# Sparse attention: the mask on GpSimd, late heads of the next tile on VectorE, a score kept for two tiles

**Profiler page.** How to read it: one execution, slowest core, us unless ns; L and a number is a source line. 1 busy time by engine, 2 the same in 40 slices (tenths; PEclk the granted TensorE clock), 3 DMA queues, 4 the chain that set the end, 5 groups by cost and what they waited for, 6 DMA issues and landing times. The chain is left out here.

```text
span 2280.6 us, 27515 instructions
## 1 busy us (share of the span) xinstructions
PE 1561.8 (68%) x6887; PEld 1090.1 (48%) x6887; DVE 1618.9 (71%) x4121; ACT 1082.0 (47%) x1608; POOL 923.6 (40%) x773
## 2 busy tenths in 40 slices
PE   3779963858574995557237788857677888867481
PEld 3357751324432774355135556536455665554450
DVE  5327847476621784777976999998559999966688
ACT  2315643553231663225215778846247787743261
POOL 1555760140055576205524354433134544512163
PEclk9979986879687998768679999988889999988595
DMA  7212316000012232100000000000000000000001
GB/s 270 111 63 82 100 56 241 1 0 0 1 38 79 66 99 67 61 1 1 0 37 1 0 0 0 0 0 0 1 1 0 0 0 0 0 0 1 1 0 37
DMA packets 36380, 80.68 MB, mean 35 GB/s; under 512 B 13264, under 2 KB 17360, under 8 KB 35664
## 3 DMA queue, kind: packets, MB, share of 16 engines
q1 hardware_dynamic: 25936, 56.61, 7.0%
q0 software_dynamic: 9216, 19.02, 2.6%
q10 hardware_dynamic: 1152, 4.19, 0.5%
HBM read 39.64 MB, written 40.14 MB: 35 GB/s over the span
## 5 line engine op out<-in xcount | busy, mean ns | idle before, releaser
L2553 PE MATMUL ea_p_s<-e_ikt,ea_iqs 128*128 128x512 f32 x1024 | 283.4, 419 | 53.8 <-ACT ea_relu L2628 46.6
L2628 ACT ACTIVATE ea_relu<-ea_p_s 128x1024 f32<-128x1024 f32 x256 | 251.2, 1027 | 92.6 <-PE ea_p_s L2553 85.4
L2499 POOL TENSOR_TENSOR ea_relu<-ea_relu,e_tiebreak 128x1024 f32<-128x1024 f32 x64 | 150.7, 2375 | 252.5 <-ACT ea_relu L2634 252.5
L2553 PEld LDWEIGHTS ea_p_s<-e_ikt,ea_iqs 128*128 128x128 f32 x1024 | 183.6, 191 | 137.5 <-ACT ea_relu L2628 79.7
L2714 DVE MAX8 ea_cand<-ea_score 128x8 f32<-128x64 f32 x1024 | 180.9, 264 | 7.7 <-DVE ea_score L2707 7.7
L2506 POOL TENSOR_TENSOR ea_relu<-ea_relu 128x1024 f32<-128x1024 f32 x64 | 150.4, 2372 | 0.6 <-ACT ea_relu L2634 0.6
L2559 PE MATMUL ea_p_l<-e_kt,ea_qs 128*128 128x512 f32 x256 | 123.2, 605 | 39.8 <-DVE g_x L2777 39.8
L2634 ACT ACTIVATE ea_relu<-ea_relu,ea_first_weights 128x1024 f32<-128x1024 f32 x128 | 140.0, 1149 | 0.2 <-POOL ea_first_weights L2489 0.2
L2573 PE MATMUL ea_p_l<-ea_probt,e_v 128*128 128x128 f32 x1024 | 126.8, 284 | 7.4 <-ACT ea_probt L2645 7.4
L2567 PE MATMUL ea_p_l<-g_ident,ea_prob 128*128 128x128 f32 x512 | 74.2, 307 | 83.3 <-ACT ea_prob L2638 83.3
L2573 PEld LDWEIGHTS ea_p_l<-ea_probt,e_v 128*128 128x128 f32 x1024 | 121.3, 198 | 18.2 <-ACT ea_probt L2645 17.9
(11 more groups left out here) (712 smaller groups left out, 4357.0 us busy)
## 6 DMA issues: line engine op xcount, KB each, us to landing
x_slots<-early_zeros SPq DMA_DIRECT2D x16, 650.0 KB, 7.0
y_rows<-early_zeros SPq DMA_DIRECT2D x16, 512.0 KB, 7.9
ae_rows<-x_slots SPq DMA_DIRECT2D x8, 650.0 KB, 5.5
ce_rows<-x_slots SPq DMA_DIRECT2D x8, 650.0 KB, 5.3
ae_weights<-w_top SPq DMA_DIRECT2D x16, 256.0 KB, 2.9
ce_weights<-w_top SPq DMA_DIRECT2D x16, 256.0 KB, 2.8
af_w1t<-w1t_top SPq DMA_DIRECT2D x1, 2048.0 KB, 8.7
af_w<-w_top SPq DMA_DIRECT2D x1, 2048.0 KB, 13.7
```

The lines of the kernel that those rows point to most:

```text
L2499: nc.gpsimd.tensor_tensor(part, part, tiebreak[:, half * HALF:(half + 1) * HALF], ALU.add).then_inc(pooled.sem, 1)
L2553: last = nc.tensor.matmul(p_s[:, k % 2, c * GROUP:(c + 1) * GROUP], iqs[:, h, :], ikt[:, part, at:at + GROUP], start=(part == 0), stop=(pa ...
L2628: nc.scalar.activation(relu[:, k, :], p_s[:, k % 2, :], ACT.Relu).then_inc(rectified.sem, 1)
```

**Starting point.**

| | before |
|---|---|
| median of 3 executions | 2282.61 us (2280.46 to 2282.95) |
| profiled execution | 2282.45 us, span 2280.6 us |
| TensorE granted clock, mean of the span | 0.862 |
| busy share of the span: PE, DVE, ACT, POOL | 68%, 71%, 47%, 40% |
| 1700 to 2020 us, in the second batch's tiles: PE, DVE, ACT, POOL busy | 259.6, 292.0, 239.5, 160.4 of 320 us; granted clock 0.99 |
| ACT rectifies one unit (128x1024), weighs one unit | 1027 ns, 1149 ns |
| ACT exponential of one tile (128x2048) | 2001 ns |
| PE score matmul, 128x512, x1024 | 419 ns |
| DVE compare that makes the mask (128x2048) | 1275 ns median |
| POOL add of two units (128x1024) | 2372 ns |

**Task.**

```python
head_scores = jax.nn.relu(jnp.einsum('bqhd,bkd->bhqk', iq, ik))      # 4 index heads of 64
index_scores = jnp.einsum('bhqk,bqh->bqk', head_scores, iw)
_, top_idx = jax.lax.top_k(index_scores, 32)
mask = mask.at[..., top_idx].set(True)
attn_bias = jnp.where(mask, 0.0, -jnp.inf)
logits = jnp.einsum('bqd,bkd->bqk', Q, K) * scale + attn_bias
attn = jax.nn.softmax(logits, axis=-1)
attn_out = jnp.einsum('bqk,bkd->bqd', attn, V)
return attn_out @ w_o.T + b_o
```

**Change tried.** GpSimd now adds the two weighed early heads into one of two copies of `score`, and later adds the late heads' sum. VectorE weighs the late heads of the next tile into its own sum (which starts from the tie breaker) while GpSimd compares the score with the threshold over the whole tile (`hide`) and makes the flags (`flag`). The lists of TensorE and ScalarE are put in a new order: units 4 to 7 of the next tile and 0 to 3 of the one after it are scored and rectified in one turn. Lines left out declare buffers and semaphores or put the first and last turns in place.

```diff
@@ -2475,9 +2479,14 @@
...
@@ -2490,47 +2499,77 @@
...
-            def break_ties(n):
+            def sum_pair(n, par):
                 for half in range(HALVES):
-                    part = relu[:, half, :]
                     pool.wait_ge(weighed.sem, weighed.ready(FIRST * n + half))
-                    nc.gpsimd.tensor_tensor(part, part, tiebreak[:, half * HALF:(half + 1) * HALF], ALU.add).then_inc(pooled.sem, 1)
-
-            def add_second_head(n):
-                for half in range(HALVES):
-                    part = relu[:, half, :]
-                    pool.wait_ge(pooled.sem, pooled.ready(FIRST * n + half))
                     pool.wait_ge(weighed.sem, weighed.ready(FIRST * n + 2 + half))
-                    nc.gpsimd.tensor_tensor(part, part, relu[:, 2 + half, :], ALU.add).then_inc(pooled.sem, 1)
-
-            def ahead_of(n, at_last=False):
-
-                pool.wait_ge(scored.sem, scored.ready(UNITS * n + UNITS - 1))
-                last_pair(n + 1)
-                pool.wait_ge(logits.sem, logits.free(n))
+                    pool.wait_ge(masked.sem, masked.free(n))
+                    nc.gpsimd.tensor_tensor(score[:, par, side(half)], relu[:, half, :], relu[:, 2 + half, :], ALU.add)\
+                        .then_inc(paired.sem, 1)
+
+            def add_late_heads(n, par, half):
+                pool.wait_ge(paired.sem, paired.ready(2 * n + half))
+                pool.wait_ge(added.sem, added.ready(FIRST * n + 2 + half))
+                nc.gpsimd.tensor_tensor(score[:, par, side(half)], score[:, par, side(half)], relu[:, FIRST + half, :], ALU.add)\
+                    .then_inc(totalled.sem, 1)
+
+            def hide(n, par, behind):
+                if behind:
+                    pool.wait_ge(prob_t.sem, prob_t.ready(2 * n - 1))
+                pool.wait_ge(threshold.sem, threshold.ready(n))
+                pool.sem_inc(pdone, 1)
+                pool.wait_ge(pdone, 1)
+                nc.gpsimd.tensor_scalar(prob[:, :], score[:, par, :], best[:, 7:8], -MASKED, ALU.is_lt, ALU.mult).then_inc(hidden.sem, 1)
+
+            def flag(n):
+                pool.wait_ge(emptied.sem, emptied.ready(n))
+                pool.sem_inc(pdone, 1)
+                pool.wait_ge(pdone, 2)
+                nc.gpsimd.tensor_scalar(crowded[:, :], eighth[:, :], NONE, None, ALU.is_le).then_inc(pdone, 1)
+                pool.wait_ge(pdone, 3)
+                pool.sem_clear(pdone)
+                nc.gpsimd.tensor_scalar(unsure[:, :], after[:, :], best[:, 7:8], crowded[:, :], ALU.is_ge, ALU.max).then_inc(flagged.sem, 1)
+
+            def body(n, par, behind=True, ahead=2):
                 take_queries(n)
-                pool.wait_ge(weighed.sem, weighed.ready(FIRST * n + 3))
-                take_weights(n + 1)
-                break_ties(n + 1)
-                if not at_last:
+                if ahead > 1:
                     pool.wait_ge(scored.sem, scored.ready(UNITS * (n + 1) + 3))
                     first_pair(n + 2)
-                add_second_head(n + 1)
+                if ahead > 0:
+                    sum_pair(n + 1, 1 - par)
+                if ahead > 1:
+                    pool.wait_ge(scored.sem, scored.ready(UNITS * (n + 1) + UNITS - 1))
+                    last_pair(n + 2)
+                    pool.wait_ge(weighed.sem, weighed.ready(FIRST * (n + 1) + 3))
+                    take_weights(n + 2)
+                hide(n, par, behind)
+                flag(n)
+                if ahead > 0:
+                    for half in range(HALVES):
+                        add_late_heads(n + 1, 1 - par, half)
...
-            def body(n, behind=True, ahead=True):
-                if ahead:
-                    pe.wait_ge(first_queries.sem, first_queries.ready(n + 1))
-                    score_units(n + 1, range(2))
+            def body(n, behind=True, ahead=2):
+                if ahead > 0:
+                    pe.wait_ge(last_queries.sem, last_queries.ready(n + 1))
+                    score_units(n + 1, (4, 5))
                 if behind:
                     transpose_probs(n - 1)
-                if ahead:
-                    score_units(n + 1, range(2, FIRST))
+                if ahead > 0:
+                    score_units(n + 1, (6, 7))
                 if behind:
                     attend(n - 1)
                 pe.wait_ge(queries.sem, queries.ready(n))
@@ -2593,21 +2632,26 @@
                 take_logits(n, (1,))
                 if behind:
                     project(n - 1)
+                if ahead > 1:
+                    pe.wait_ge(first_queries.sem, first_queries.ready(n + 2))
+                    score_units(n + 2, (0, 1))
 
                 pe.wait_ge(finished.sem, finished.free(n))
                 take_logits(n, (0,)).then_inc(logits.sem, 1)
-                if ahead:
-                    pe.wait_ge(last_queries.sem, last_queries.ready(n + 1))
-                    score_units(n + 1, range(FIRST, UNITS))
+                if ahead > 1:
+                    score_units(n + 2, (2, 3))
...
             def rectify(n, units):
                 for k in units:
                     act.wait_ge(scored.sem, scored.ready(UNITS * n + k))
-                    if k < HALVES:
-                        act.wait_ge(added.sem, added.free(FIRST * n + k))
-                    elif k < FIRST:
-                        act.wait_ge(pooled.sem, pooled.free(FIRST * n + k))
+                    if k < FIRST:
+                        act.wait_ge(paired.sem, paired.free(2 * n + k % 2))
+                    elif k < FIRST + HALVES:
+                        act.wait_ge(totalled.sem, totalled.free(2 * n + k % 2))
                     else:
-                        act.wait_ge(added.sem, added.free(FIRST * n + k - FIRST))
+                        act.wait_ge(added.sem, added.free(FIRST * n + 2 + k % 2))
...
-            def body(n, behind=True, ahead=True):
-                rectify(n, range(FIRST, UNITS))
+            def body(n, behind=True, ahead=2):
                 if behind:
                     exponentials(n - 1)
-                if ahead:
-                    rectify(n + 1, range(2))
+                if ahead > 0:
+                    weigh(n + 1, 1)
+                    rectify(n + 1, (4, 5))
                 if behind:
                     keep_transposed(n - 1)
-                if ahead:
-                    weigh(n + 1, 0)
-                    rectify(n + 1, range(2, FIRST))
+                if ahead > 0:
+                    rectify(n + 1, (6, 7))
                 if behind:
                     keep_output(n - 1)
-                if ahead:
-                    weigh(n + 1, 1)
-
-            rectify(0, range(2))
+                if ahead > 1:
+                    rectify(n + 2, (0, 1))
+                    weigh(n + 2, 0)
+                    rectify(n + 2, (2, 3))
...
@@ -2680,8 +2729,19 @@
...
+            def late_heads(n, units):
+                for k in units:
+                    h, half = divmod(k, 2)
+                    part = relu[:, FIRST + half, :]
+                    dve.wait_ge(rectified.sem, rectified.ready(UNITS * n + k))
+                    if h == 3:
+                        dve.wait_ge(added.sem, added.ready(FIRST * n + half))
+                    nc.vector.scalar_tensor_tensor(part, relu[:, k, :], weight(n, h), tiebreak[:, side(half)] if h == 2 else part,
+                                                   ALU.mult, ALU.add).then_inc(added.sem, 1)
+
+            def select(n, par, behind=True, ahead=True):
                 steps = [0]
 
                 def link(ins):
@@ -2695,45 +2755,39 @@
                     dve.sem_clear(vdone)
                     steps[0] = 0
 
-                for k in range(FIRST, UNITS):
-                    h, half = divmod(k, 2)
-                    part = score[:, half * HALF:(half + 1) * HALF]
-                    step = FIRST * n + k - FIRST
-                    dve.wait_ge(rectified.sem, rectified.ready(UNITS * n + k))
-                    if h == 2:
-                        dve.wait_ge(pooled.sem, pooled.ready(FIRST * n + 2 + half))
-                    else:
-                        dve.wait_ge(added.sem, added.ready(step - 2))
-                    nc.vector.scalar_tensor_tensor(part, relu[:, k, :], weight(n, h), relu[:, half, :] if h == 2 else part,
-                                                   ALU.mult, ALU.add).then_inc(added.sem, 1)
-
-                dve.wait_ge(added.sem, added.ready(FIRST * n + FIRST - 1))
+                def settled():
+
+                    dve.sem_inc(vdone, 1)
+                    steps[0] += 1
+                    dve.wait_ge(vdone, steps[0])
+
+                dve.wait_ge(totalled.sem, totalled.ready(2 * n + 1))
                 dve.sem_inc(vdone, 1)
                 restart()
                 for k in range(SPANS):
-                    last = nc.vector.max(cand[:, k, :], score[:, :].rearrange("p (j k) -> p k j", k=SPANS)[:, k, :])
```

(129 more changed lines are left out.)

**Effect.** Run time went up by 4.4%.

| | before | after |
|---|---|---|
| median, runs of both on one chip | 2281.53 us (2277.7 to 2282.95) | 2381.59 us (2379.6 to 2385.49) |
| ratio to before, 95% interval | | 1.0444 [1.0428, 1.0461] |
| span of the profiled execution | 2280.6 us | 2380.0 us |
| GpSimd busy | 923.6 us | 1226.2 us |
| VectorE busy | 1618.9 us | 1667.2 us |

The forecast was 2303 us in a range of 2272 to 2326. The direction was right and the size was not: 100 us were added where 20 were forecast.

The account below looks back on a forecast made before the run. The prediction took the turn shared by ScalarE and TensorE, 22.0 us a tile, as the bound: 0.8 us more a tile over some 28 tiles, 22 us slower, with the other effects about cancelling, gave 2303 us, range 2272 to 2326.

Parts of the forecast that it names:

- VectorE bounds the tiles before, 21.2 us each: Steady tiles before the change: VectorE sets the pace at 21.2 us; without compare and flag it alone would need about 19.6.
- GpSimd's loop: Each tile: GpSimd's mask, flags and two adds, 11.2 us with handoffs, plus VectorE's search, 8.8: 20.1 us, under 21.2.
- The mask was priced at 5.38 us: GpSimd's compare in each tile, priced at 5.38 us from its only comparable operation.
- The flags were priced at 0.7 us: GpSimd's two flag operations in each tile, claimed to take about 0.7 us together.
- The stretch from search to threshold: VectorE's search down to the threshold in each tile, claimed to take another 8.8 us.
- the way to a faster kernel: Shared turn overlaps better, GpSimd's 20.1 us sets the pace: 1.1 us less over 32 tiles, 2247 us; faster 0.22.
- ScalarE and TensorE's new turn: Each tile: ScalarE's list, attend, logits, project, then rectifying and weighing before the next exponential; 22.0 us, 0.8 more a tile.
- The sum itself: Whole kernel: 0.8 us more a tile over some 28 tiles, 22 us, giving 2303 us.
- the parts up to the projection: Start of the shared turn: ScalarE's list 8.0 us, attend 3.6, three logits chunks 2.6, project 0.4, summed as 14.7.
- Fill, last turn and the repeated selection cancel: Outside the steady tiles: longer fill, shorter last turn and slack around the one repeated selection about cancel.

**Why the forecast had the right sign and a fifth of the size.**

The main cause of the measured time is GpSimd's serial row of work, mask, flags and two adds, which with VectorE's search closes a ring of 24.1 us a tile where a tile took 21.2. With the mask alone put back on VectorE the kernel took 2313.1 us in place of 2381.6: 68.5 of the 100 us.

- *VectorE bounds the tiles before, 21.2 us each, and the change takes work off it, so that it alone would need 19.6.* The first half is right: 21.2 us in the steady tiles of batch two. The second is not: VectorE's busy time rose from 1618.9 to 1667.2 us, above all because its first late-head operation of nearly every tile takes 4.81 us beside the mask where it took 1.27.
- *GpSimd's loop is 20.1 us and does not bind.* This is the step that failed. It takes 24.13 us, and it binds: VectorE's search waits 1.42 us for it in a steady tile. Three terms were too small. The mask was priced at 5.38 us from a `TENSOR_SCALAR` of the same size, but that one had a single step; with comparison and multiplication it takes 7.19 us (+1.8). The flags were priced at 0.7 us and take 2.55 (+1.85), because they run beside VectorE's late heads. The stretch from search to threshold was 9.43 and not 8.8 us (+0.6). The forecast did name this loop as what could set the pace, but at 20.1 us, as the way to a faster kernel.
- *Each engine's operations keep their length when the work is moved beside the other's.* This was never said but taken for granted, and it is false here. With only VectorE's two operations beside the flags turned into ones with a single operand in SBUF, of the same length, the flags fell from 0.88 and 1.43 us to 0.22 and 0.38 and the kernel to 2339.6 us. Taken alone this is worth 42 us and the mask's second step 40 us (2341.5 us without it). They can't be added to the 68.5, since all three shorten one ring until the next limit is met.
- *ScalarE and TensorE's new turn takes 22.0 us and sets the pace.* It did not set the pace in the changed kernel. It came nearest to showing itself with the mask back on VectorE and GpSimd's late adds held until the last late head: there a tile of batch two took 21.7 us, so I was at least 0.3 too high, and one of batch one 22.7, where a table load of 1.28 us that used to fall into idle time is now part of the turn and where I had not looked. From first to last exponential of both batches that kernel took 11.5 us more than the one before, where the forecast had 22. So the forecast came to "slower" over a turn that would by itself have cost about half of that, and the sign was right for a wrong reason, by luck.
- *The sum itself* is off by a little and changes nothing here: 0.8 us over 28 tiles on top of 2282.6 is 2305 and not 2303 us, and the parts up to the projection add up to 14.6 and not 14.7.
- *Fill, last turn and the repeated selection cancel.* Wrong. The first exponential of batch one comes 14.4 us later, and between the batches there are 11.6 us more: 26 us, against 1.5 us saved behind the last exponential. The traces divide the 26. The first search of batch one comes 6.6 us later, that of batch two comes 3.6 us later behind batch one's last exponential, 10 us in all; before each of them VectorE waits 4.8 us for GpSimd, which now has two adds behind VectorE's late heads. From a first search to its exponential it takes 22.6 us where it took 14.7, 16 us in all; the next tile's late heads, 8.5 us beside the mask, now stand in between. With the mask back on VectorE 11.9 and 8.1 us of the fill remain (11.2 ahead of the first searches, 8.8 behind them), 20 of the 30 us by which the span of that kernel is still longer than before.

What stays open: why the first rectified unit of batch one is already 2.4 us later in the changed kernel (1229.4 us against 1227.0), ahead of any of the reordered work. This is part of the 6.6 us.

**What to carry to other kernels.**

Work that is moved to the slower, less busy engine has to be priced as a row, end to end, up to the point where the busy engine waits for it again; 40% busy says nothing about that. Price it from rows with the same number of steps and operands. And before two engines are set to work side by side, look in the trace for places where they already overlap with two operands in SBUF on VectorE: the kernel before had them in its first tile, where VectorE's first two late heads took 4.66 us in place of 2.5 beside GpSimd's add, and a 0.40 us cast on GpSimd took 1.42.

**What the runs showed of the hardware.**

VectorE and GpSimd hold each other up, whichever comes second, and beside the adds and the flags the lengths fit a wait and not a slower pace. A VectorE operation with two operands in SBUF took 4.81 us in place of 1.27 when it started 0.86 us into GpSimd's mask, and an operation of this kind on single values a partition took 3.41 us when it started 1.2 us into it. A late head took 3.37 us in place of 1.27 when it started 0.10 us after GpSimd's add of 2.38 us. The other way round, with the mask back on VectorE, GpSimd's flag on 128x1 values took 3.39 us in place of 0.38 when it started 0.37 us into a run of VectorE's two-operand operations, and ended 0.1 us after the third of them. VectorE operations with one operand in SBUF (the search, reductions, the masked logits, whose second operand is in PSUM) kept their length and held nothing: 1.21 us for the masked logits beside the adds. The compare is the exception: it has one such operand and takes 1.28 us for 2048 values on VectorE, and GpSimd's first flag, started 0.29 us behind it, took 1.07 us in place of 0.22 and ended 0.08 us after it.

The Trainium skill says this in "SBUF — State Buffer", section "Who interferes with whom": a VectorE instruction with two SBUF inputs contends with a GpSimd instruction that reads SBUF, one with at most one such input outside the two-port modes does not, and issue order decides who blocks. The traces agree, with one difference. In the section "SBUF: two separate sides" of that page the Trainium skill has the second engine fully blocked for the whole instruction of the first. Against an add on GpSimd that fits (3.37 is 1.27 and the 2.3 us that were left of the add, within 0.2), but the 7.19 us mask let go of VectorE early: the held operation ended 5.67 us after the mask's start, and the next one ran at full speed with 1.6 us of the mask still to go. GpSimd's spans are rough, but this one repeats in the steady tiles. Why the mask lets go early stays open.

A GpSimd `TENSOR_SCALAR` over 128x2048 float values costs 5.4 to 5.5 us with one step and 7.1 to 7.2 with two, whether it compares with a constant or with a value per partition; VectorE does the same in 1.28.
